# Conv and scan blocks on one core: who adds the second block's residual and output bias

## The chip, the cores and the metric

The kernel runs on one core of one Trainium2 chip. The metric is the device time of one execution in microseconds. A core has TensorE (PE, with PEld its weight loads), VectorE (DVE), ScalarE (ACT), GpSimd (POOL) and the DMA queue that SyncE (SP) issues. Each engine works through its own list of instructions in order, and they wait for one another through semaphores.

## The reference

For each of 16 images x with 192 channels and 32 x 32 = 1024 tokens:

```
x = x + L0(group_norm(x))
x = x + L1(group_norm(x))
...
def L1(x):  # a selective scan over the tokens, state 16 per channel
    proj = seq @ W_proj.T + b_proj      # x_in, delta, B, C
    y = scan(x_in, softplus(delta + dt_bias), A, B, C) + x_in * D
    return y @ W_out.T + b_out
```

L0 is a projection, a depthwise 3x3 convolution, a chunked state space product over 12 heads in 8 chunks of 128 tokens, a layer norm, a gate and an output projection. x after L0 is called x1 below. What the change touches is the last line: `out = x1 + y @ W_out.T + b_out`.

## The kernel before, in words

Channels lie on partitions. 192 channels don't fit in 128, so x1 is kept as `x1a` (channels 0 to 127, all 1024 tokens) and `x1b` (channels 128 to 191; the two halves of the tokens, 512 each, on partitions 0 to 63 and 64 to 127). Both have two buffers by the parity of the image, `par`.

The program is a series of passes, `run(b, par, scan, end, first, more)`, each of 48 steps s. In pass b the scan of image b (its second block) runs beside the first block of image b + 1. The 16 images thus take 18 passes; twelve of them in the middle are six turns of a hardware loop with two passes each. Every engine has its own `run`, which walks through the same steps and emits what falls to it; the order within a step is written out by hand.

The scan of an image has 48 units: 24 for the first half of the tokens, 24 for the second. In step s VectorE makes the scan of unit s - 1 (L1292, `hst`) and the scan's input of unit s (L1279, `wr`); ScalarE makes the decays (L993), GpSimd multiplies the states by C (L782, `hc`) and saves the last column (L785), and TensorE sums the states over a pair of units (`sum_states`, `hc` times `sel`). A unit can't be scanned before GpSimd has taken the one three earlier out of the ring. When a half is summed, ScalarE copies it out of the bank as `y1a` and `y1b`.

`finish(n, s, h, par)` then makes the output projection of half h of image n, at END_AT = (38, 10): half 0 at steps 38 to 41 of its own pass, half 1 at steps 10 to 13 of the next pass. With j = s - END_AT[h], TensorE multiplies x1a by an identity into a bank of PSUM at j = 0 and adds `wo1a` times y1a and `wo1b` times y1b onto it at j = 1; the same for x1b at j = 2 and 3. ScalarE copies the bank over x1a with the bias `boc` at j = 1 (L1013) and over x1b at j = 3 (L1018). At step 19 SyncE stores the image, after `out_ready`. x1a and x1b are overwritten in place.

What stands around it:

- Half 1, steps 10 to 13: TensorE's last of four convolutions is at step 10 (of the next image), after the identity of x1a; ScalarE copies it out at step 11 with a table load on each side. From step 13 on the chunks follow; VectorE's first attention multiply (L1158) is at step 15, behind ScalarE's exponentials (L877) and TensorE.
- Half 0, steps 36 to 44: the group norm of x1 of the next image: VectorE's statistics at step 36, TensorE's group sums at 37 and 38 (`mv,ga`, `gq,ga`), VectorE's variance (L1095) at 39 and normalise (L1099, L1100) at the start of step 40. TensorE's four projections of the second block (`xna,wt1a`) are at steps 40 to 43. At step 41 VectorE takes the statistics of the x after that (`loaded_stats`); at step 42 it makes the softplus (L1104 to L1107) behind ScalarE's part, at 43 the product u (L1257) behind ScalarE's copy of the third projection (L960), at 44 the group variance of the x after that (L1095) behind TensorE. At step 0 of the next pass it normalises that x (L1099), and TensorE's first projections wait for it.

Of the kernel before, what the change touches and what calls it, by code (L numbers as in the profile page):

```python
# [17 lines left out]
ALU = mybir.AluOpType  # L18
ACT = mybir.ActivationFunctionType
# [9 lines left out]
CB_ = C - P  # L29
# [23 lines left out]
HALF = L // 2  # L53
# [30 lines left out]
END_AT = (38, 10)  # L84
# [99 lines left out]
def build(nc, scratch, x_d, inw_d, cw_d, cb_d, dtb_d, alog0_d, d0_d, nw_d, nb_d, outw_d,  # L184
          wp_d, bp_d, alog1_d, d1_d, dtb1_d, wo_d, bo_d, out_d):
    with ExitStack() as ctx:  # L186
# [6 lines left out]
        def sig(name, per_image):  # L193
            return Signal(sem(name), per_image)

        bank = [ctx.enter_context(nc.psum_tensor(f"bank{i}", [P, 512], F32)) for i in range(8)]
# [3 lines left out]
        B_LAST = ((6, 7), (0, 1))  # L200
# [6 lines left out]
        ident = sb("ident", [P, P])  # L207
# [14 lines left out]
        wo1a = sb("wo1a", [P, C])  # L222
# [15 lines left out]
        boc = sb("boc", [P, 2])  # L238
# [167 lines left out]
        hc_ready = sig("hc_ready", UNITS)  # L406
        y_sum_ps = sig("y_sum_ps", BATCHES)
        y1_copied = sig("y1_copied", 4)
        x1_ps = sig("x1_ps", 4)
        o1_ps = sig("o1_ps", 4)  # L410
        out_ready = sig("out_ready", 4)
        stored = sig("stored", 48)
# [392 lines left out]
        def _(act):  # L805
# [198 lines left out]
                act.wait_ge(y_sum_ps.sem, y_sum_ps.at(n, HALF_BATCHES * (hf + 1)))  # L1004
                nc.scalar.copy(y1b[r, :], bank[B_YSUM][r, :]).then_inc(y1_copied.sem, 1)

            def finish(n, s, h, par):

                j = s - END_AT[h]
                t = slice(h * HALF, (h + 1) * HALF)  # L1010
                if j == 1:
                    act.wait_ge(o1_ps.sem, o1_ps.at(n, 2 * h + 1))
                    nc.scalar.activation(x1a[par][:, t], bank[B_LAST[h][0]][:, :], ACT.Identity,  # L1013
                                         bias=boc[:, 0:1]).then_inc(out_ready.sem, 1)
                if j == 3:
                    act.wait_ge(o1_ps.sem, o1_ps.at(n, 2 * h + 2))
                    r = slice(h * CB_, (h + 1) * CB_)
                    nc.scalar.activation(x1b[par][r, :], bank[B_LAST[h][1]][r, :], ACT.Identity,  # L1018
                                         bias=boc[r, 1:2]).then_inc(out_ready.sem, 1)

            def run(b, par, scan, end, first, more):
                step = Steps(act, act_steps, b + 1)
                mid_step = Steps(act, act_mid_steps, b)
                for s in range(SLOTS if scan or first else END_AT[1] + END_STEPS):
                    if scan:

                        for i in range(decays_made(s - 1) if s else 0, decays_made(s)):
                            decay(b, i, end, first)
                    if scan:
                        second_half(b, s, par, mid_step)  # L1030
                    if first:
                        first_block(b + 1, s, step, 1 - par, scan, end)
                    if scan:
                        for hf in range(2):
                            if s == hf * HU + BATCH * WIDE_BATCHES + 2:
                                copy_wide(b, hf)
                        if s == HU + 2:
                            copy_rest(b, 0)
                    if end:
                        if s == 2:  # L1040
                            copy_rest(b - 1, 1)
                        finish(b - 1, s, 1, 1 - par)
                    if scan:
                        finish(b, s, 0, par)
                assert not first or step.done == ACT_STEPS, step.done

            passes(act, run)
# [2 lines left out]
        def _(dve):  # L1050
# [231 lines left out]
            def scan_unit(n, i, prev):  # L1282
# [7 lines left out]
                if hf:  # L1290
                    dve.wait_ge(carried.sem, carried.at(n, g + 1))
                nc.vector.tensor_tensor_scan(hst[:, i % HRING, :], decay_of(i), wr[:, i % WRING, :],  # L1292
                                             carry[:, g:g + 1] if hf else 0.0, ALU.mult, ALU.add).then_inc(scanned.sem, 1)

            early = Steps(dve, dve_early_steps, 0)
            loaded_stats(0, early)
            group_deviation(0, 0, early)
# [2 lines left out]
            def run(b, par, scan, end, first, more):  # L1300
# [3 lines left out]
                for s in range(SLOTS if scan or first else END_AT[1] + END_STEPS):  # L1304
# [11 lines left out]
                                softplus_piece(b, piece, mid_step)  # L1316
                    if first:
                        first_block_later(b + 1, s, step, 1 - par, end)
                    if more and s == EARLY_AT:
                        loaded_stats(b + 2, early)  # L1320
                    if more and s == EARLY_AT + 2:
# [8 lines left out]
        def _(pe):  # L1330
# [9 lines left out]
            def mm(out, lhsT, rhs, start, stop):  # L1340
                return nc.tensor.matmul(out, lhsT, rhs, start=start, stop=stop, skip_group_check=True)  # L1341
# [273 lines left out]
            def finish(n, s, h, par):  # L1615

                j = s - END_AT[h]
                if not 0 <= j < END_STEPS:
                    return
                r = slice(h * CB_, (h + 1) * CB_)  # L1620
                t = slice(h * HALF, (h + 1) * HALF)
                m, late = divmod(j, 2)
                c = slice(m * P, C if m else P)
                o = bank[B_LAST[h][m]][r if m else slice(0, P), :]
                if not late and m:
                    mm(o, ident[r, r], x1b[par][r, :], True, False).then_inc(x1_ps.sem, 1)
                elif not late:
                    mm(o, ident[:, :], x1a[par][:, t], True, False).then_inc(x1_ps.sem, 1)
                else:

                    pe.wait_ge(x1_ps.sem, x1_ps.at(n, 2 * h + m + 1))
                    pe.wait_ge(y1_copied.sem, y1_copied.at(n, 2 * (h + 1)))
                    mm(o, wo1a[:, c], y1a[:, :], False, False)
                    mm(o, wo1b[r, c], y1b[r, :], False, True).then_inc(o1_ps.sem, 1)

            def run(b, par, scan, end, first, more):
# [82 lines left out]
```

## Time and profile before

| | |
|---|---|
| median of 3 runs | 3322.38 us (3321.34 to 3331.78) |
| span of the profiled execution, first to last instruction | 3318.1 us |
| outside the span, by the median | 4.3 us |
| TensorE, weight loads | 2745.2 us (83%), 1384.3 us (42%) |
| VectorE | 2732.5 us (82%) |
| ScalarE | 1935.1 us (58%) |
| GpSimd | 1813.3 us (55%) |
| mean granted clock of TensorE | 0.918 of 2.4 GHz |

The span runs from the first to the last instruction of one profiled execution; its own device time is not recorded, so the median of the runs stands for it, 4.3 us above the span. Busy time is an average over stages with different limits; which engine waits for which at a place is read from the timeline there.

### The profile page before, as it was taken

What the parts mean: (1) busy time and instruction counts of PE and PEld (TensorE: products, weight loads), DVE (VectorE), ACT (ScalarE), POOL (GpSimd) and SP (SyncE); (2) the same over time, 40 slices, a digit from 0 to 9 for tenths busy, and PEclk for the clock granted to TensorE, in tenths of its full rate; (3) what the DMA queues carried; (4) which work ended last, traced back from release to release, by engine and by line L of the source; (5) the groups of instructions that cost most, each with busy time, mean ns of one, the idle gap of its engine ahead of it and who ended that gap; (6) DMA issues with size and microseconds to landing.
All of it is one profiled execution on the core that took longest, in us unless ns stands there. A gap on an engine that the chain in (4) does not pass through costs nothing. (4 is left out here: it accounts for less than half of the span.)

```text
span 3318.1 us, 60972 instructions
## 1 busy us (share of the span) xinstructions
PE 2745.2 (83%) x20064; PEld 1384.3 (42%) x20064; DVE 2732.5 (82%) x4350; ACT 1935.1 (58%) x4169; POOL 1813.3 (55%) x1620
## 2 busy tenths in 40 slices
PE   2878888888888888888888888889788888888855
PEld 1444535354352634435253453535345353533510
DVE  1358979888897988889888898988889798888987
ACT  1647475574747657475664747556474755747442
POOL 2116555564655556465555655556565555646576
PEclk8989899998989989899998999989898998989966
DMA  1123141422414142141423315152231414224131
GB/s 37 41 75 95 49 141 55 135 82 75 115 51 135 60 123 95 49 136 50 127 74 101 102 45 150 39 143 74 88 105 48 140 55 138 80 68 118 45 111 55
DMA packets 107438, 290.89 MB, mean 88 GB/s; under 512 B 26605, under 2 KB 28249, under 8 KB 107097
## 3 DMA queue, kind: packets, MB, share of 16 engines
q1 hardware_dynamic: 107096, 286.70, 28.9%
q8 instruction: 170, 2.79, 0.4%
q14 instruction: 172, 1.40, 0.2%
HBM read 181.83 MB, written 39.85 MB: 67 GB/s over the span
## 5 line engine op out<-in xcount | busy, mean ns | idle before, releaser
L782 POOL TENSOR_TENSOR hc<-hst,bcrep 128x512 f32<-128x512 f32 x768 | 1185.7, 1544 | 771.7 <-DVE hst L1292 751.2
L1341 PE MATMUL bank<-hc,sel 128*32 128x512 f32 x1536 | 441.9, 660 | 158.3 <-POOL hc L782 158.3
L1292 DVE TENSOR_TENSOR_SCAN hst<-dec,wr 128x512 f32<-128x512 f32 x320 | 501.9, 1569 | 49.1 <-ACT dec L993 30.4
L1279 DVE TENSOR_TENSOR wr<-durep,bcrep 128x512 f32<-128x512 f32 x768 | 514.0, 669 | 6.0 <-DMA bcrep<-bc_rows 6.0
L993 ACT ACTIVATE bank<-durep,aneg 128x512 f32<-128x512 f32 x304 | 209.1, 689 | 439.8 <-DVE hst L1292 380.0
L877 ACT ACTIVATE ssd<-bank,ncs 128x128 f32<-128x128 f32 x1536 | 439.2, 388 | 15.4 <-PE bank L1341 14.9
L993 ACT ACTIVATE dec<-durep,aneg 128x512 f32<-128x512 f32 x464 | 332.6, 730 | 111.8 <-DVE hst L1292 91.2
L1341 PE MATMUL bank<-xna,wt0a 128*128 128x128 f32 (+2 forms) x1024 | 317.0, 402 | 40.3 <-DVE xnb L1100 32.9
L1292 DVE TENSOR_TENSOR_SCAN hst<-bank,carry,wr 128x512 f32<-128x512 f32 x240 | 307.2, 1280 | 12.2 <-ACT bank L993 0.3
L1341 PE MATMUL bank<-ssd,wcv 64*32 64x512 f32 (+1 forms) x6144 | 311.6, 549 | 0.0
L1158 DVE TENSOR_TENSOR ssd<-ssd,bank 128x1536 f32<-128x1536 f32 x128 | 224.5, 1754 | 97.4 <-PE bank L1341 56.5
L741 POOL TENSOR_TENSOR ssd<-ssd,wend 128x384 f32<-128x384 f32 x112 | 175.0, 1562 | 198.0 <-ACT ssd L929 198.0
L748 POOL TENSOR_TENSOR lrs<-lve,neghalf 128x1 f32<-128x1 f32 x128 | 92.4, 722 | 338.8 <-DVE lve L1151 338.8
L1421 PE MATMUL bank<-ident,csum 128*128 128x128 f32 x1536 | 245.4, 283 | 26.4 <-ACT ssd L877 21.2
L929 ACT COPY ssd<-bank 128x512 f32<-128x512 f32 x128 | 75.3, 588 | 305.3 <-PE bank L1436 305.3
L785 POOL COPY carry<-hst 128x1 f32<-128x1 f32 x384 | 248.7, 648 | 0.0
L1341 PEld LDWEIGHTS bank<-xna,wt0a 128*128 128x128 f32 (+1 forms) x1024 | 176.6, 205 | 169.7 <-issue 86.1
L1421 PEld LDWEIGHTS bank<-ident,csum 128*128 128x128 f32 x1536 | 170.9, 138 | 134.8 <-issue 64.2
L1341 PE MATMUL bank<-ssd,wo 128*128 128x128 f32 (+1 forms) x1536 | 215.4, 283 | 7.2 <-DVE x1b L1172 7.2
L1341 PE MATMUL bank<-ssd 128*32 128x128 f32 (+1 forms) x3296 | 213.6, 294 | 0.0
L1341 PEld LDWEIGHTS bank<-hc,sel 128*32 128x32 f32 x1536 | 58.4, 111 | 361.0 <-POOL hc L782 235.7
L1292 DVE TENSOR_TENSOR_SCAN hst<-dec,carry,wr 128x512 f32<-128x512 f32 x144 | 196.0, 1361 | 2.2
(194 smaller groups left out, 4862.7 us busy)
## 6 DMA issues: line engine op xcount, KB each, us to landing
durep<-scratch SPq DMA_DIRECT2D x192, 512.0 KB, 3.9
bcrep<-bc_rows SPq DMA_DIRECT2D x128, 512.0 KB, 4.5
ssd<-stage SPq DMA_DIRECT2D x384, 140.4 KB, 2.9
ssd<-bcst SPq DMA_DIRECT2D x128, 74.4 KB, 2.5
xa<-in_x_dram SPq DMA_DIRECT2D x16, 512.0 KB, 3.7
scratch<-u SPq DMA_DIRECT2D x32, 256.0 KB, 2.1
scratch<-delta SPq DMA_DIRECT2D x32, 256.0 KB, 2.4
out_dram<-x1a SPq DMA_DIRECT2D x16, 512.0 KB, 4.9
```

The costliest lines, as they stand in the source:

```text
L741: nc.gpsimd.tensor_tensor(xw[:, c % 2, :].rearrange("p (h d) -> p h d", d=HD), xtok[:, c % 2, 0:DI].rearrange("p (h d) -> p h d", d=HD), b ...
L748: nc.gpsimd.tensor_tensor(lrs[:, k], lve[:, k], neghalf[:, 0:1], ALU.pow).then_inc(lrs_ready.sem, 1)
L782: nc.gpsimd.tensor_tensor(hc[:, i % CRING, :], hst[:, i % HRING, :], bcrep[:, g, 1, :], ALU.mult).then_inc(hc_ready.sem, 1)
L785: nc.gpsimd.tensor_copy(carry[:, i:i + 1], hst[:, i % HRING, HALF - 1:HALF]).then_inc(carried.sem, 1)
L877: ins = nc.scalar.activation(att[:, c % 2, h, :], bank[ROW_BANKS[r]][:, k * Q:(k + 1) * Q], ACT.Exp, bias=ncs[:, c, h:h + 1])
L929: nc.scalar.copy(xtok[:, c % 2, :], bank[B_XY][:, :]).then_inc(xt_copied.sem, 1)
L993: nc.scalar.activation(decay_of(i), durep[:, j % SLOTS_DU, 0, :], ACT.Exp, scale=aneg1[:, g * NB + k:g * NB + k + 1]).then_inc(decay_ready ...
L1158: nc.vector.tensor_tensor(a, a, bc(bank[B_CBT][:, 0:Q].unsqueeze(1), [P, NH, Q]), ALU.mult).then_inc(att_ready.sem, 1)
L1279: nc.vector.tensor_tensor(wr[:, i % WRING, :], durep[:, j % SLOTS_DU, 1, :], bcrep[:, g, 0, :], ALU.mult).then_inc(w_made.sem, 1)
L1292: nc.vector.tensor_tensor_scan(hst[:, i % HRING, :], decay_of(i), wr[:, i % WRING, :], carry[:, g:g + 1] if hf else 0.0, ALU.mult, ALU.add ...
L1341: return nc.tensor.matmul(out, lhsT, rhs, start=start, stop=stop, skip_group_check=True)
L1421: nc.tensor.matmul(ps[:, k * Q:(k + 1) * Q], bc(csum[:, 0, c, h:h + 1], [P, P]), ident[:, :], start=(k == 0), stop=False, is_transpose=Tru ...
```

## The change

In the second block's output projection TensorE no longer multiplies x1 by the identity: the bank is begun by `wo1a` times y1a. ScalarE's copies with the bias go too. Instead VectorE adds the bank, the bias and x1 in one `scalar_tensor_tensor`, in place over x1a or x1b, at the same steps (j = 1 and 3), at the end of the step but ahead of `loaded_stats`. `out_ready` is raised by VectorE, `x1_ps` is gone.

```diff
--- before.py
+++ after.py
@@ -406,7 +406,6 @@
         hc_ready = sig("hc_ready", UNITS)
         y_sum_ps = sig("y_sum_ps", BATCHES)
         y1_copied = sig("y1_copied", 4)
-        x1_ps = sig("x1_ps", 4)
         o1_ps = sig("o1_ps", 4)
         out_ready = sig("out_ready", 4)
         stored = sig("stored", 48)
@@ -1004,20 +1003,6 @@
                 act.wait_ge(y_sum_ps.sem, y_sum_ps.at(n, HALF_BATCHES * (hf + 1)))
                 nc.scalar.copy(y1b[r, :], bank[B_YSUM][r, :]).then_inc(y1_copied.sem, 1)
 
-            def finish(n, s, h, par):
-
-                j = s - END_AT[h]
-                t = slice(h * HALF, (h + 1) * HALF)
-                if j == 1:
-                    act.wait_ge(o1_ps.sem, o1_ps.at(n, 2 * h + 1))
-                    nc.scalar.activation(x1a[par][:, t], bank[B_LAST[h][0]][:, :], ACT.Identity,
-                                         bias=boc[:, 0:1]).then_inc(out_ready.sem, 1)
-                if j == 3:
-                    act.wait_ge(o1_ps.sem, o1_ps.at(n, 2 * h + 2))
-                    r = slice(h * CB_, (h + 1) * CB_)
-                    nc.scalar.activation(x1b[par][r, :], bank[B_LAST[h][1]][r, :], ACT.Identity,
-                                         bias=boc[r, 1:2]).then_inc(out_ready.sem, 1)
-
             def run(b, par, scan, end, first, more):
                 step = Steps(act, act_steps, b + 1)
                 mid_step = Steps(act, act_mid_steps, b)
@@ -1039,9 +1024,6 @@
                     if end:
                         if s == 2:
                             copy_rest(b - 1, 1)
-                        finish(b - 1, s, 1, 1 - par)
-                    if scan:
-                        finish(b, s, 0, par)
                 assert not first or step.done == ACT_STEPS, step.done
 
             passes(act, run)
@@ -1292,6 +1274,20 @@
                 nc.vector.tensor_tensor_scan(hst[:, i % HRING, :], decay_of(i), wr[:, i % WRING, :],
                                              carry[:, g:g + 1] if hf else 0.0, ALU.mult, ALU.add).then_inc(scanned.sem, 1)
 
+            def finish(n, s, h, par):
+
+                j = s - END_AT[h]
+                if j == 1:
+                    t = slice(h * HALF, (h + 1) * HALF)
+                    dve.wait_ge(o1_ps.sem, o1_ps.at(n, 2 * h + 1))
+                    nc.vector.scalar_tensor_tensor(x1a[par][:, t], bank[B_LAST[h][0]][:, :], boc[:, 0:1], x1a[par][:, t],
+                                                   ALU.add, ALU.add).then_inc(out_ready.sem, 1)
+                if j == 3:
+                    r = slice(h * CB_, (h + 1) * CB_)
+                    dve.wait_ge(o1_ps.sem, o1_ps.at(n, 2 * h + 2))
+                    nc.vector.scalar_tensor_tensor(x1b[par][r, :], bank[B_LAST[h][1]][r, :], boc[r, 1:2], x1b[par][r, :],
+                                                   ALU.add, ALU.add).then_inc(out_ready.sem, 1)
+
             early = Steps(dve, dve_early_steps, 0)
             loaded_stats(0, early)
             group_deviation(0, 0, early)
@@ -1316,6 +1312,10 @@
                                 softplus_piece(b, piece, mid_step)
                     if first:
                         first_block_later(b + 1, s, step, 1 - par, end)
+                    if end:
+                        finish(b - 1, s, 1, 1 - par)
+                    if scan:
+                        finish(b, s, 0, par)
                     if more and s == EARLY_AT:
                         loaded_stats(b + 2, early)
                     if more and s == EARLY_AT + 2:
@@ -1618,19 +1618,13 @@
                 if not 0 <= j < END_STEPS:
                     return
                 r = slice(h * CB_, (h + 1) * CB_)
-                t = slice(h * HALF, (h + 1) * HALF)
                 m, late = divmod(j, 2)
                 c = slice(m * P, C if m else P)
                 o = bank[B_LAST[h][m]][r if m else slice(0, P), :]
-                if not late and m:
-                    mm(o, ident[r, r], x1b[par][r, :], True, False).then_inc(x1_ps.sem, 1)
-                elif not late:
-                    mm(o, ident[:, :], x1a[par][:, t], True, False).then_inc(x1_ps.sem, 1)
-                else:
-
-                    pe.wait_ge(x1_ps.sem, x1_ps.at(n, 2 * h + m + 1))
+                if late:
+
                     pe.wait_ge(y1_copied.sem, y1_copied.at(n, 2 * (h + 1)))
-                    mm(o, wo1a[:, c], y1a[:, :], False, False)
+                    mm(o, wo1a[:, c], y1a[:, :], True, False)
                     mm(o, wo1b[r, c], y1b[r, :], False, True).then_inc(o1_ps.sem, 1)
 
             def run(b, par, scan, end, first, more):
```

## Rows read from the trace of the kernel before

**Rows 1.** The page, head and part 1: busy us (share of the span) xinstructions

```profile
span 3318.1 us, 60972 instructions
...
PE 2745.2 (83%) x20064; PEld 1384.3 (42%) x20064; DVE 2732.5 (82%) x4350; ACT 1935.1 (58%) x4169; POOL 1813.3 (55%) x1620
```

**Rows 2.** Timeline of TensorE at h=1: start us, us, engine, line, operation

```profile
1452.06 1.90 PE L1341 MATMUL bank<-x1a,ident 128*128 128x512 f32 x2
...
1454.11 6.13 PE L1341 MATMUL bank<-ssd,wcv 64*32 64x512 f32 x96
...
1461.23 1.12 PE L1341 MATMUL bank<-y1b,wo1b 64*128 64x512 f32 x2
```

**Rows 3.** Timeline of VectorE at h=1; in brackets idle before, releaser

```profile
1458.38 2.14 DVE L1292 TENSOR_TENSOR_SCAN hst<-dec,wr 128x512 f32<-128x512 f32 x1
...
1465.88 1.23 DVE L1292 TENSOR_TENSOR_SCAN hst<-dec,wr 128x512 f32<-128x512 f32 x1 [2.00 <-ACT dec L993]
...
1472.40 1.76 DVE L1158 TENSOR_TENSOR ssd<-ssd,bank 128x1536 f32<-128x1536 f32 x1 [2.81 <-PE bank L1341]
```

**Rows 4.** Timeline of TensorE at h=0, first kind of pass

```profile
1574.78 2.05 PE L1341 MATMUL bank<-x1a,ident 128*128 128x512 f32 x2
...
1578.77 1.12 PE L1341 MATMUL bank<-y1b,wo1b 64*128 64x512 f32 x2
...
1580.80 1.98 PE L1341 MATMUL bank<-xna,wt1a 128*128 128x512 f32 x4
...
1587.74 1.07 PE L1341 MATMUL bank<-y1b,wo1b 64*64 64x512 f32 x2
```

**Rows 5.** Timeline of VectorE at h=0, first kind of pass

```profile
1576.42 0.67 DVE L1279 TENSOR_TENSOR wr<-durep,bcrep 128x512 f32<-128x512 f32 x1
1577.01 1.75 DVE L1099 TENSOR_SCALAR xna<-x1a,gm,gr 128x1024 f32<-128x1024 f32 x1
...
1582.28 0.67 DVE L1279 TENSOR_TENSOR wr<-durep,bcrep 128x512 f32<-128x512 f32 x1
...
1587.17 1.14 DVE L1104 TENSOR_SCALAR u<-ssd 128x512 f32<-128x512 f32 x1 [0.26 <-ACT ssd L970]
...
1593.58 0.69 DVE L1257 TENSOR_TENSOR u<-delta,xcm 128x512 f32<-128x512 f32 x1 [1.32 <-ACT xcm L960]
...
1598.74 0.16 DVE L1095 TENSOR_SCALAR gv<-bank 128x2 f32<-128x2 f32 x1 [1.84 <-PE bank L1341]
...
1606.23 0.88 DVE L1099 TENSOR_SCALAR xna<-xa,gm,gr 128x1024 f32<-128x1024 f32 x1 [1.45 <-issue]
```

**Rows 6.** Windows: stretch, us, PE busy, granted clock, DMA share, GB/s

```profile
1569.40:1578.70 9.30, 9.23 (x24) 0.51 0.58 187
1376.20:1386.50 10.30, 10.24 (x19) 0.50 0.22 84
```

**Rows 7.** Timeline of VectorE at h=0, second kind of pass

```profile
1392.99 0.43 DVE L1104 TENSOR_SCALAR u<-ssd 128x512 f32<-128x512 f32 x1 [2.97 <-ACT ssd L970]
...
1399.40 0.69 DVE L1257 TENSOR_TENSOR u<-delta,xcm 128x512 f32<-128x512 f32 x1 [2.03 <-ACT xcm L960]
...
1404.56 0.16 DVE L1095 TENSOR_SCALAR gv<-bank 128x2 f32<-128x2 f32 x1 [1.84 <-PE bank L1341]
```

**Rows 8.** Timeline of ScalarE: x1a copy, second kind, first and last of seven

```profile
404.40 0.69 ACT L1013 ACTIVATE x1a<-bank,boc 128x512 f32<-128x512 f32 x1 [3.81 <-PE bank L1341]
...
2952.02 0.69 ACT L1013 ACTIVATE x1a<-bank,boc 128x512 f32<-128x512 f32 x1 [3.81 <-PE bank L1341]
```

**Rows 9.** Groups of instructions, whole span: xcount | busy us, mean ns

```profile
L1341 PE MATMUL bank<-x1a,ident 128*128 128x512 f32 x64 | 64.0, 1103 | 0.0
...
L1122 DVE TENSOR_TENSOR ssd<-bank,cexp 128x384 f32<-128x384 f32 x112 | 61.4, 549 | 0.0
...
L1341 PE MATMUL bank<-x1b,ident 64*64 64x512 f32 x64 | 34.2, 614 | 0.0
...
L1107 DVE SCALAR_TENSOR_TENSOR delta<-delta,u 128x512 f32<-128x512 f32 x48 | 33.2, 692 | 1.6
```

## The prediction

> **What bounds the kernel now.** I read the page's part 1 first. TensorE and VectorE are both busy for five sixths of a span of 3318.1 us, ScalarE for 58% [rows 1]; neither of the two leaders alone sets the end, so the question is which of them waits for the other at the places that the change touches. There are two such places in a steady pass: the "h=1" finish (steps 10 to 13), where the previous image's second half leaves, and the "h=0" finish (steps 38 to 41), where the own image's first half leaves. I read each on the timeline, TensorE first and then VectorE, and looked at the brackets (what VectorE waited for).
>
> At h=1 TensorE runs identity, convolution, projections without a gap [rows 2]. VectorE does its scans ahead of it, and waits 2.00 us for a decay of ScalarE and then 2.81 us for TensorE before the first attention multiply [rows 3]. So there TensorE and ScalarE set the end and VectorE has 4.8 us to give.
>
> At h=0 the order is reversed: TensorE's group sums, its identity matmul and the projections [rows 4] interleave with VectorE's normalise, which gates the next projection, and VectorE waits only 0.26, 1.32 and 1.84 us afterwards, 3.4 in all [rows 5]. From there to the next pass's first fill VectorE is the path: its normalise at step 0 gates TensorE. TensorE starts this place at its lower level (1.2 GHz): granted clock 0.51 from 1569.4 to 1578.7 us in one pass, 0.50 from 1376.2 to 1386.5 in another [rows 6]. In passes of the second kind, where the low level lasts longer, VectorE's three waits are 2.97, 2.03 and 1.84 us, 6.8 in all [rows 7]. ScalarE's x1a copy tells the kinds apart: it waits about 3.8 us in seven of the 15 passes that prepare a next image, at 404 us first and at 2952 last [rows 8], and at least 0.8 less in the other eight.
>
> **The change, part by part.**
>
> *Removed from TensorE:* 32 identity matmuls of x1a and 32 of x1b, each recorded as two: 64.0 + 34.2 = 98 us busy [rows 9], 2.0 and 1.07 us each. *Removed from ScalarE:* 64 copies of 0.69 us [rows 8]; ScalarE is busy 58% and at h=0 it waits for the bank, so this saves waiting alone. The semaphore for x1 goes with the matmul it followed, at nothing, since both were on TensorE in order.
>
> *Added to VectorE:* 64 adds, bank + bias + x1. The trace has no such form of 512 columns out of a bank. From below, the same operation on SBUF alone takes 0.692 us; from above, a two-operand add out of a bank takes 0.549 us for 384 columns, which in proportion is 0.73 for 512 [rows 9]. I take 0.69, which is 64 x 0.69 = 44 us in all. Rows with 64 partitions cost as much as 128.
>
> *The wait that moves.* On ScalarE the wait for the projection had only a decay or a copy behind it. On VectorE it stands at the end of steps 11, 13, 39 and 41, and behind it stand the next scan, and at step 41 the three statistics of the next x; for the scans wait GpSimd and TensorE, for the statistics the next image's normalise. What each wait costs:
>
> h=0, first (step 39). VectorE is free at 1577.1 (1576.42 + 0.67) [rows 5]. Without the identity, the two projections begin where it did, at 1574.78 [rows 4], and at the low level each takes about 2.05 as the identity did: the bank is done at 1578.9. VectorE waits 1.8 and works 0.7: 2.5 late. If the clock were high it would be 1576.9, no wait. The normalise that follows took 1.75 us beside GpSimd's multiply; 2.5 us later that multiply is over and it should take the 0.88 of the other normalise in [rows 5], so 0.9 comes back: 1.6 to 1.8 late. TensorE's next projection began at 1580.80 [rows 4] since TensorE was occupied; now it waits for the normalise until about 1580.9, so nothing is gained there.
>
> h=0, second (step 41). VectorE was free at 1582.95 (1582.28 + 0.67) and is now free at 1584.7. The bank behind it was done at 1588.8 (1587.74 + 1.07) [rows 4], and is done 1.0 earlier without x1b's identity: 1587.8. VectorE waits 3.1 and works 0.7. It is then 1.8 + 3.8 = 5.6 late; the three later waits give back 3.4 [rows 5], so 2.2 us per pass reach the next image. In the other kind the projections run slower: VectorE's 2.97 against 0.26 [rows 5, 7] says they come up to 2.7 later, so its second wait is 3.1 to 5.8, taken as 4.5. It is then 1.8 + 4.5 + 0.7 = 7.0 late, of which 6.8 come back [rows 7]; a wait is not always usable in full, so I take 0.6, between 0.2 and 1.2. Sum at h=0: 8 x 2.2 + 7 x 0.6 = 22 us.
>
> h=1. The convolution starts up to 1.9 us earlier without x1a's identity [rows 2]. I take 1.0, what the identity costs at the high level, since the convolution of 6.13 us then takes over its low-level stretch. The bank was done at 1462.35 (1461.23 + 1.12) [rows 2], now at 1461.3. VectorE stands ready at 1458.3, when its next scan began [rows 3]: it waits 3.0 us and works 0.7, and at step 13 again 0.7 without a wait: 4.4. Against it stand 2.00 and 2.81 of waiting, and 0.9 because the delayed scan no longer runs beside GpSimd (2.14 against 1.23) [rows 3]: 5.7. But the other two engines do not come their whole 2.1 us earlier: ScalarE's next decays wait for the scans that are now late, and its exponentials stand behind them. I count nothing, between 1.3 saved and 0.7 lost, in 14 passes.
>
> Tail: the last image's two identities, 2.0 and 1.07 [rows 9], come out of a stretch where nothing else runs; between 0 and 3.1, taken as 1.5 saved. In the last scanning pass VectorE's adds fit beside GpSimd's multiplies.
>
> Sum: +22 + 0 - 1.5 = +20.5 us on the profiled span of 3318.1; some 4 us lie around it, as the median of the runs is 3322.4, and nothing in the change touches these. 3322.4 + 20.5 = 3343.
>
> **A rule set against it.** VectorE is busy 82% and ScalarE 58% [rows 1]. The Trainium skill, Perfetto Trace Analysis, section Optimizing Scalar/DVE Operations, advises to move work from a saturated VectorE to ScalarE; this change goes the other way. By that rule alone all of the added work would show, the third rival below; the brackets say instead that part of it falls into waits that VectorE had anyway, and that the new waits matter more than the work.
>
> **The rivals.**
>
> 1. *VectorE's waits take everything in, and TensorE's time comes back* (faster). The place is h=1 and h=0 alike; the price is x1a's and x1b's identity at the high level, 2 x 1.07 in 14 passes, 30 us, and 1.5 at the tail: 3291. It decides itself where VectorE arrives: the bank would have to be done by 1458.4 and by 1584.7. For it: VectorE's 2.00 and 2.81 us wait at h=1. Against it: the bank comes 3 us later than that at both.
>
> 2. *The clock is at its high level when the first h=0 projections run* (no difference). TensorE's busy pattern ahead of it changes, and [rows 6] shows that the level differs from pass to pass there. Then step 39 has no wait: 0.7 instead of 2.5 late, the projections follow earlier, and VectorE ends some 0.3 us ahead of the mean of both kinds, 14 x 0.3 = 4, with the tail 5: 3317. Against it: both kinds are low there.
>
> 3. *VectorE is the bound everywhere* (slower still): 44 us come on top, less the tail: 3365. For it: 82% busy. Against it: brackets of 4.8 us at h=1.
>
> 4. *TensorE stays at its low level longer* (slowest). With 98 us of work gone TensorE idles beside the normalise, and the second pair of projections at step 41 runs low: 2.05 instead of 1.07 each, 2.0 us per pass more in the second wait, with nothing left to cover it: 15 x 2.0 = 30 on top of 3343, 3373. For it: the second kind of pass, low until 1386.5. The Trainium skill, TensorE: Matmul & The Clock Gate, section What's actually happening, has the throttled state as the default that activity releases; by it, less activity right after the gap would hold the low level longer. Against it: the projections at step 40 follow within 2 us.
>
> **How the numbers follow.** Chances: my forecast 0.50 (own range 3332 to 3358), rival 1 0.10, rival 2 0.17, rival 3 0.12, rival 4 0.11. A difference of 0.3% (10 us) is about what a measurement of this kernel tells from none. Slower: 0.50 + 0.12 + 0.11, less 0.03 for the forecast's low end: 0.70. Within 0.3%: 0.17 and that 0.03: 0.20. Faster: 0.10. The range runs from rival 2, 3314, to rival 4, 3374; it leaves out rival 1 and a little above.
>
> **What the profile after would show.** Right: the added operation at 0.69 us with an idle bracket that names TensorE, near 3 us at h=1's first and h=0's second, near 2 at h=0's first; the three waits behind it at steps 42 to 44 gone or nearly so; the waits for the decay and before the attention multiply at h=1 smaller; the normalise of x1a near 0.9 us. Wrong: brackets under 1 us on the added operation (rivals 1 and 2), the old waits still there behind it (then delay was carried by something else), a mean granted clock clearly below before's (rival 4).

## The result, and the profile after

The changed kernel takes 3407.9 us (median of 4 runs, 3404.8 to 3411.5), the kernel before 3321.9 us on the same chips: a ratio of 1.0254, 95% interval 1.0236 to 1.0272. It is slower by 86 us. The forecast was 3343, its range 3314 to 3374: the sign is as forecast, the size is four times as large.

The page's head and part 1 after, against [rows 1]:

```profile
span 3408.2 us, 60685 instructions
...
PE 2765.6 (81%) x19936; PEld 1386.1 (41%) x19936; DVE 2783.4 (82%) x4414; ACT 1895.3 (56%) x4105; POOL 1809.4 (53%) x1620
```

VectorE gained 51 us of work, ScalarE lost 40. TensorE issues 128 matmuls less and is still busy for 20 us more: it ran longer at its lower level (mean granted clock 0.893, before 0.918). The groups of the added operation, whole span (xcount | busy us, mean ns | idle before, releaser):

```profile
L1283 DVE SCALAR_TENSOR_TENSOR x1a<-bank,boc,x1a 128x512 f32<-128x512 f32 x32 | 24.0, 750 | 83.3 <-PE bank L1341 83.3
L1288 DVE SCALAR_TENSOR_TENSOR x1b<-bank,boc,x1b 64x512 f32<-64x512 f32 x32 | 24.0, 750 | 72.0 <-PE bank L1341 71.5
```

48 us of adds bring 155 us of waiting for TensorE. VectorE at h=0 in a typical pass, to be laid beside [rows 5, 7]:

```profile
1616.65 0.75 DVE L1283 SCALAR_TENSOR_TENSOR x1a<-bank,boc,x1a 128x512 f32<-128x512 f32 x1 [1.79 <-PE bank L1341]
1617.32 0.80 DVE L1081 TENSOR_SCALAR xna<-x1a,gm,gr 128x1024 f32<-128x1024 f32 x1
...
1626.75 0.74 DVE L1288 SCALAR_TENSOR_TENSOR x1b<-bank,boc,x1b 64x512 f32<-64x512 f32 x1 [4.44 <-PE bank L1341]
...
1631.36 1.49 DVE L1086 TENSOR_SCALAR u<-ssd 128x512 f32<-128x512 f32 x1
...
1637.65 0.83 DVE L1239 TENSOR_TENSOR u<-delta,xcm 128x512 f32<-128x512 f32 x1 [0.85 <-ACT xcm L959]
...
1641.02 0.15 DVE L1077 TENSOR_SCALAR gv<-bank 128x2 f32<-128x2 f32 x1
...
1649.29 0.81 DVE L1081 TENSOR_SCALAR xna<-xa,gm,gr 128x1024 f32<-128x1024 f32 x1 [2.32 <-issue]
```

Two new waits stand there, 1.79 and 4.44 us; of the three old ones (softplus, product u, group variance) only 0.85 us is left; the wait ahead of the last row grew from 1.45 to 2.32. Of the 14 passes that have adds and prepare a further x, only five have that last wait, each the second pass of a turn of the hardware loop. TensorE beside it, against [rows 4], and its granted clock (stretch, length, TensorE busy, clock, DMA share, GB/s):

```profile
1614.54 2.07 PE L1341 MATMUL bank<-y1b,wo1b 64*128 64x512 f32 x2
...
1618.63 3.06 PE L1341 MATMUL bank<-xna,wt1a 128*128 128x512 f32 x4 [0.17 <-DVE xnb L1082]
...
1625.64 1.07 PE L1341 MATMUL bank<-y1b,wo1b 64*64 64x512 f32 x2
```

```profile
1609.50:1618.60 9.10, 8.96 (x20) 0.50 0.36 117
1618.60:1621.60 3.00, 2.97 (x4) 0.63 0.00 0
```

The same four matmuls that took 1.98 us in [rows 4] take 3.06: the lower level lasts into the next image's projection. VectorE and TensorE at h=1, for [rows 2, 3]:

```profile
1496.73 0.75 DVE L1283 SCALAR_TENSOR_TENSOR x1a<-bank,boc,x1a 128x512 f32<-128x512 f32 x1 [3.31 <-PE bank L1341]
...
1502.02 0.76 DVE L1288 SCALAR_TENSOR_TENSOR x1b<-bank,boc,x1b 64x512 f32<-64x512 f32 x1
...
1506.47 1.69 DVE L1261 TENSOR_TENSOR wr<-durep,bcrep 128x512 f32<-128x512 f32 x1
1508.24 1.75 DVE L1140 TENSOR_TENSOR ssd<-ssd,bank 128x1536 f32<-128x1536 f32 x1
...
1514.16 0.87 DVE L1112 SCALAR_TENSOR_TENSOR ydx<-xs,dcol,bank 128x128 f32<-128x128 f32 x3 [2.00 <-PE bank L1341]
```

```profile
1487.51 7.08 PE L1341 MATMUL bank<-ssd,wcv 64*32 64x512 f32 x96
...
1495.57 1.12 PE L1341 MATMUL bank<-y1b,wo1b 64*128 64x512 f32 x2
...
1507.11 0.65 PE L1421 MATMUL bank<-ident,csum 128*128 128x128 f32 x4 [2.21 <-ACT ssd L876]
```

Both old waits of [rows 3] are gone, and one of 3.31 us has come. From the add to the attention product VectorE does not stand still for more than 0.2 us at a time.

To place the loss I cut VectorE's timeline at two marks in each of the 15 passes: the statistics of x1b (step 36) to the next image's normalise of xa (step 0), called h=0, and from there to step 36 again, called h=1. Means: 37.1 and 158.2 us before, 40.5 and 160.7 after. So h=0 costs 3.33 us a pass (50 us in all), h=1 and what follows it 2.5 (38 us). The first of the 15 passes has no added operation and loses nothing, so the other 14 lose 3.6 and 2.7. What stands behind the last mark adds 4.4, what stands ahead of the first gives 2.1 back: 90 us, which is the difference of the two spans.

### The profile page after: what moved, and what is told of

It reads as the page before. It is cut to its first block and busy times, and to the rows that moved or that the text cites. A ratio compares the mean times of both kernels' runs of the same rounds, so it can differ in the third digit from the quotient of the medians.

```text
span 3408.2 us, 60685 instructions
## 1 busy us (share of the span) xinstructions
PE 2765.6 (81%) x19936; PEld 1386.1 (41%) x19936; DVE 2783.4 (82%) x4414; ACT 1895.3 (56%) x4105; POOL 1809.4 (53%) x1620
## 5 line engine op out<-in xcount | busy, mean ns | idle before, releaser
L1341 PE MATMUL bank<-hc,sel 128*32 128x512 f32 x1536 | 478.0, 706 | 171.4 <-POOL hc L781 144.6
L1261 DVE TENSOR_TENSOR wr<-durep,bcrep 128x512 f32<-128x512 f32 x768 | 528.2, 688 | 5.5 <-DMA bcrep<-bc_rows 5.5
L1341 PE MATMUL bank<-ssd,wcv 64*32 64x512 f32 (+1 forms) x6144 | 329.1, 574 | 0.0
L784 POOL COPY carry<-hst 128x1 f32<-128x1 f32 x384 | 241.5, 629 | 0.0
L1341 PE MATMUL bank<-ssd 128*32 128x128 f32 (+1 forms) x3296 | 225.3, 306 | 0.0
L1341 PEld LDWEIGHTS bank<-ssd,wo 128*128 128x128 f32 (+1 forms) x1536 | 180.8, 167 | 45.2 <-DVE x1b L1154 22.0
```

What stands on the lines that cost most here:

```text
L784: nc.gpsimd.tensor_copy(carry[:, i:i + 1], hst[:, i % HRING, HALF - 1:HALF]).then_inc(carried.sem, 1)
L1261: nc.vector.tensor_tensor(wr[:, i % WRING, :], durep[:, j % SLOTS_DU, 1, :], bcrep[:, g, 0, :], ALU.mult).then_inc(w_made.sem, 1)
```

## The experiments

Theory V: the new waits and what stands behind them in VectorE's list. Theory W: the added work. Theory C: TensorE loses its clock level when the identities go, and that costs the time. Each run was timed against the kernel before; "h=0" and "h=1" in the table are the two stretches above.

| kernel | us | ratio, 95% | h=0 | h=1 |
|---|---|---|---|---|
| before | 3321.9 | 1 | 37.1 | 158.2 |
| changed | 3407.9 | 1.0236 to 1.0272 | 40.5 | 160.7 |
| e1_h0_only | 3386.6 | 1.0160 to 1.0219 | 40.7 | 158.9 |
| e2_h1_only | 3365.4 | 1.0078 to 1.0156 | 37.8 | 160.3 |
| e3_late | 3298.6 | 0.9898 to 0.9950 | 36.2 | 157.7 |
| e4_ident_dve | 3465.4 | 1.0345 to 1.0470 | 43.8 | 161.6 |
| e5_late_ident | 3330.5 | 1.0019 to 1.0054 | 36.5 | 159.3 |
| e6_eight_columns | 3383.9 | 1.0174 to 1.0211 | 39.6 | 159.8 |
| e7_copies_first | 3411.2 | 1.0251 to 1.0291 | 40.8 | 160.5 |
| e8_stats_first | 3384.0 | 1.0169 to 1.0207 | 38.5 | 160.8 |
| e9_h0_late | 3331.1 | 1.0019 to 1.0048 | 35.9 | 160.2 |
| e10_h1_late | 3369.5 | 1.0117 to 1.0172 | 40.5 | 157.7 |
| e11_h0_second_late | 3347.9 | 1.0050 to 1.0106 | 36.3 | 160.9 |
| e12_later_h1 | 3346.3 | 1.0047 to 1.0100 | 35.9 | 161.2 |
| e13_exps_first | 3411.2 | 1.0251 to 1.0292 | 40.9 | 160.1 |
| e14_late_14 | 3298.5 | 0.9909 to 0.9945 | 35.9 | 158.1 |
| e15_late_16 | 3299.4 | 0.9923 to 0.9957 | 35.9 | 158.0 |

**One half alone.** The identities, the copies and the adds of one half are put back as before, the other half is as changed. VectorE's part of the edit for half 0 alone:

```diff
...
-                    if end:
-                        finish(b - 1, s, 1, 1 - par)
                     if scan:
                         finish(b, s, 0, par)
...
```

> Half 0 as changed (no identities, VectorE adds at steps 39 and 41), half 1 as in the kernel before (identities on TensorE, ScalarE's copies). Theory V, VectorE's new waits and what stands behind them in order: half 0 carries its own share, which the segments of the two traces put at 3.3 us in each of the 15 passes of the loop, so about +50 us and 3365 to 3380 us. Theory W, the added work on VectorE (64 adds of 0.75 us, 32 of them here): +24 us, 3346 us. Theory C, TensorE loses its clock level at half 1 because the identities are gone there: half 1 has its identities, so 3330 us or less.

> The mirror of the run on half 0: half 1 as changed (VectorE adds at steps 9 and 11 of the next pass), half 0 as in the kernel before. Theory V: the 2.5 us per pass that the segments show from the normalise in half 1 to the next pass, 3350 to 3360 us. Theory W: 32 adds of 0.75 us, 3346 us. Theory C: all of the low clock at half 1 is here, 3350 to 3360 us, with the granted clock under 0.9 in the convolution and in the stretch around the sixth projection of half 1 as in the changed kernel. V and C are told apart by the clock rows here and by the run that moves the adds.

Measured: half 0 alone costs 65 us, half 1 alone 44 (both against the median of the kernel before in the table), together more than the 86 of both at once. (Half 1's adds stand at steps 11 and 13; the expectation has them at 9 and 11.) Each is above W's 24. Each shows mainly in its own stretch: h=0 +3.6 us in e1, h=1 +2.1 in e2. Theory C in the form that the expectation gives it, a loss at half 1 alone, is out: half 1 has its identities in e1, and 65 us are lost. Whether half 0's own missing identities cost the time is decided by the runs that keep them out and move the adds, e3 and e9.

**The adds moved behind the waits.** Same identities gone, same 64 adds:

```diff
+LATE_AT = (43, 15)
...
+                    if end and s == (LATE_AT[1] if scan else END_AT[1] + END_STEPS - 1):
+                        finish(b - 1, 1, 1 - par)
+                    if scan and s == LATE_AT[0]:
+                        finish(b, 0, par)
                     if first:
                         first_block_later(b + 1, s, step, 1 - par, end)
-                    if end:
-                        finish(b - 1, s, 1, 1 - par)
-                    if scan:
-                        finish(b, s, 0, par)
```

> The whole change, but with VectorE's adds moved to where the projection's bank is long ready: both of half 0 at step 43, ahead of the product u, both of half 1 at step 15, ahead of its attention product (step 13 where no pass follows). Identities are gone and the added work is the same. Theory V: the waits are gone, what is left is at most the work, 3295 to 3325 us. Theory W: the work is all still there, about +48 us, 3370 us. Theory C: TensorE still lacks the identities, so half 1 still loses its level, about 3345 us.

Measured: 3298.6 us, 109 less than the changed kernel and 23 less than the kernel before. The groups of the adds in that run, and its head and part 1:

```profile
L1286 DVE SCALAR_TENSOR_TENSOR x1b<-bank,boc,x1b 64x512 f32<-64x512 f32 x32 | 23.8, 745 | 3.5 <-PE bank L1339 3.0
L1282 DVE SCALAR_TENSOR_TENSOR x1a<-bank,boc,x1a 128x512 f32<-128x512 f32 x32 | 23.8, 743 | 8.2 <-PE bank L1339 8.2
```

```profile
span 3297.1 us, 60685 instructions
...
PE 2723.4 (83%) x19936; PEld 1370.5 (42%) x19936; DVE 2778.9 (84%) x4414; ACT 1895.0 (57%) x4105; POOL 1818.1 (55%) x1620
```

The adds take the same 48 us, the 155 us of waiting ahead of them are 12. W and C fall: VectorE's work is all there, the mean granted clock is 0.902, below the kernel before, and the kernel is the faster one.

**Identities kept, VectorE evicts.** A copy with bias at the places of the change, identities as before. The first of the two copies:

```diff
...
+                    nc.vector.tensor_scalar(x1a[par][:, t], bank[B_LAST[h][0]][:, :], boc[:, 0:1], None, ALU.add).then_inc(out_ready.sem, 1)
...
```

> Identity matmuls kept on TensorE as in the kernel before; only the copies out of the bank, with the output bias, are moved from ScalarE to VectorE at the places where the change has its adds. Theory V: the waits are the same as in the changed kernel or longer by an identity, 3400 to 3440 us. Theory W: about +40 to 48 us, 3370 us. Theory C: TensorE has its identities, 3322 to 3330 us.

Measured: 3465 us, 57 above the changed kernel. With the identities ahead of the projections VectorE's waits are longer still, 203 us in all where the changed kernel has 155. C predicted the opposite.

**What the late adds gain.** e3 with the identities issued into a bank that is then overwritten. TensorE's part of the edit:

```diff
...
+                if not late and m:
+                    mm(o, ident[r, r], x1b[par][r, :], True, False)
+                elif not late:
+                    mm(o, ident[:, :], x1a[par][:, t], True, False)
+                else:
...
```

> The run with the adds late (steps 43 and 15), with one thing put back: TensorE's identity matmuls are issued in their old places, into the bank that the projection then overwrites, so they cost their time and change nothing. It asks where the 24 us come from by which the late adds beat the kernel before. If they come from TensorE's freed time (98 us busy, 2.0 and 1.07 us at each place): 3320 us or more. If they come from ScalarE's 64 copies being gone: 3298 to 3305 us. In between: both.

Measured: 3330.5. The identities are worth 32 us of the 98 that they keep TensorE busy. Against the kernel before this run has ScalarE's copies gone and VectorE's adds in their place: 6 to 18 us slower by the interval. So 48 us of added work cost about 12 where they wait for next to nothing, with whatever ScalarE's missing copies give back counted in.

**Work taken out, waits kept.**

> The changed kernel, but each of the 64 adds works on the first 8 of its 512 columns: the residual and bias of the second block are left out for the other columns. The waits, their places and what stands behind them stay. Theory W, the added work: the adds shrink from 0.75 to about 0.1 us, 40 us less, 3368 us. Theory V, the waits: the next thing waits for the same bank, only the work behind the wait is shorter; what follows the first wait comes 0.65 us earlier and then waits for the same projections, so 10 to 25 us less, 3383 to 3398 us.

The first of the two adds:

```diff
...
-                    nc.vector.scalar_tensor_tensor(x1a[par][:, t], bank[B_LAST[h][0]][:, :], boc[:, 0:1], x1a[par][:, t],
+                    nc.vector.scalar_tensor_tensor(x1a[par][:, t][:, 0:8], bank[B_LAST[h][0]][:, 0:8], boc[:, 0:1], x1a[par][:, t][:, 0:8],
...
```

```profile
L1283 DVE SCALAR_TENSOR_TENSOR x1a<-bank,boc,x1a 128x8 f32<-128x8 f32 x32 | 7.2, 225 | 82.3 <-PE bank L1341 82.3
L1288 DVE SCALAR_TENSOR_TENSOR x1b<-bank,boc,x1b 64x8 f32<-64x8 f32 x32 | 7.2, 225 | 73.9 <-PE bank L1341 73.4
```

Measured: 24 us less. The add shrank by 0.52 us, 34 us in all, and the waiting stayed at 156. So 62 of the 86 us are there with next to no work in the adds.

**ScalarE's order at h=0.** Seeing the 0.85 us wait of u for ScalarE's xcm copy, I thought that ScalarE's copies, which stand behind decays that wait for VectorE's late scans, kept the old waits from absorbing the delay:

```diff
+                    copies_first = 42 <= s <= 44
-                    if scan:
+                    if scan and not copies_first:
...
+                    if scan and copies_first:
+                        for i in range(decays_made(s - 1), decays_made(s)):
+                            decay(b, i, end, first)
```

> The changed kernel, with ScalarE's decays of steps 42 to 44 put behind its copies of the same steps (the BC copy and the xcm copies), which in the changed kernel stand behind a decay that waits for VectorE's late scan. If that order is why the three later waits of VectorE move along with its delay and do not absorb it: 1 to 2 us less per pass, 3380 to 3395 us. If ScalarE's order does not matter there: 3408 us within 8. If the decays, now later, make the scans late: more than 3415 us.

Measured: 3411, no difference. VectorE in that run:

```profile
1618.79 0.80 DVE L1085 TENSOR_SCALAR xna<-x1a,gm,gr 128x1024 f32<-128x1024 f32 x1
...
1638.19 1.75 DVE L1243 TENSOR_TENSOR u<-delta,xcm 128x512 f32<-128x512 f32 x1
...
1642.49 0.15 DVE L1081 TENSOR_SCALAR gv<-bank 128x2 f32<-128x2 f32 x1
```

The wait of u is gone as meant, but u now takes 1.75 us and not 0.83, and the group variance comes 23.70 us after the normalise, as in the changed kernel (1641.02 - 1617.32). Without the wait u runs beside GpSimd's multiply. My explanation fell: behind the second wait VectorE had no slack left that ScalarE could have given back.

**ScalarE's order at h=1.** The same edit for other steps, exponentials ahead of decays:

```diff
-                    copies_first = 42 <= s <= 44
+                    copies_first = 11 <= s <= 15
```

> The changed kernel, with ScalarE's decays of steps 11 to 15 put behind its exponentials of the same steps. In the changed kernel one of these decays waits 1.29 us for VectorE's late scan and one 1.28 us for a load, and TensorE behind them 1.34 and 1.99 us for the exponentials. If that order carries half 1's loss: 15 to 40 us less, 3368 to 3393 us. If it is VectorE's own list (a wait of 3.3 to 4.4 us and 1.5 us of adds against what it had to give): 3408 us within 8. If the later decays make the scans late: more.

```profile
1703.36 0.75 DVE L1287 SCALAR_TENSOR_TENSOR x1a<-bank,boc,x1a 128x512 f32<-128x512 f32 x1 [4.41 <-PE bank L1345]
...
1714.82 1.75 DVE L1144 TENSOR_TENSOR ssd<-ssd,bank 128x1536 f32<-128x1536 f32 x1
```

Measured: 3411, no difference. From the add to the attention product it is 11.46 us; in the changed kernel 11.51 (1508.24 - 1496.73). That stretch is VectorE's own list: two adds and four scans with their products.

**The wait filled.** Only the order of VectorE's instructions at step 41 differs:

```diff
+                    if more and s == EARLY_AT:
+                        loaded_stats(b + 2, early)
                     if end:
                         finish(b - 1, s, 1, 1 - par)
                     if scan:
                         finish(b, s, 0, par)
-                    if more and s == EARLY_AT:
-                        loaded_stats(b + 2, early)
```

> The changed kernel, with the three statistics of the next x ahead of the wait of step 41 and not behind it, so that 4.4 us of waiting are filled with work that has to be done anyway. Theory V: 1.5 to 2 us less per pass, 3378 to 3388 us. Theory W: the same work in another order, 3408 us. If TensorE's group means are not what the next image waits for, also 3408 us.

```profile
1614.31 0.74 DVE L1288 SCALAR_TENSOR_TENSOR x1b<-bank,boc,x1b 64x512 f32<-64x512 f32 x1 [2.02 <-PE bank L1341]
```

Measured: 24 us less. The second wait is 2.02 us and not 4.44, by the 2.2 us of statistics that now stand ahead of it.

**Which wait.** The adds of one half, or one add, moved as in e3, the rest as changed. For half 0 (for half 1 it is the other of the two lines of e3, for the second add alone `j == 3` becomes step 43):

```diff
+                    if scan and s == LATE_AT[0]:
+                        finish_late(b, 0, par)
                     if first:
                         first_block_later(b + 1, s, step, 1 - par, end)
                     if end:
                         finish(b - 1, s, 1, 1 - par)
-                    if scan:
-                        finish(b, s, 0, par)
```

> The changed kernel with the adds of half 0 alone moved to step 43; half 1 adds where the change has them. Theory V: what half 0 costs goes and its part of the late run's gain comes, by the segments from step 36 to the next pass's first normalise 4.3 us in each of 15 passes, 64 us: 3344 us, and what is left over the kernel before is half 1's. Theory that the loss of one half is mainly brought on by the other (the two halves of the change, run alone, cost 64 and 42 us, together more than both at once): half 0 removed takes less than 45 us away, over 3363 us.

> The mirror: the adds of half 1 alone moved to step 15, ahead of its attention product; half 0 adds where the change has them. Theory V: 3.0 us in each pass by the segments, 45 us less: 3363 us. Theory C for this half (TensorE's lost clock level comes from the identity that is gone, not from what VectorE's wait holds up): the loss at half 1 stays, 3400 us or more.

> The changed kernel with only the second add of half 0 (x1b, step 41, behind a wait of 4.4 us) moved to step 43; the first add of half 0, with its wait of 1.8 us ahead of the normalise, stays, and half 1 as well. If the second wait carries half 0's loss, as the prediction's terms have it (4.4 + 0.7 against 1.8 + 0.7 less 0.9): 35 to 45 us less, 3363 to 3373 us. If the first wait, which holds up the normalise and with it the projections, carries it: 15 us less at most, over 3393 us.

Measured: half 0 late 77 us less, half 1 late 38 less, both 109 (e3). The second add of half 0 alone gives 60 of half 0's 77, where 35 to 45 were expected; the first, whose wait is only 1.79 us, the other 17. In e9 h=0 is 35.9, less than in the kernel before, with half 0's identities out: Theory C falls for that half too. In e10 h=1 is back to 157.7: half 1's loss goes with its wait, though its identity stays out.

**How far the adds can be moved.** Half 1's adds at step 18, 14 and 16 instead of 15:

```diff
-LATE_AT = (43, 15)
+LATE_AT = (43, 18)
```

> The run with the adds late, with half 1's two adds moved on from step 15 to step 18, where VectorE waits 2.39 us for TensorE between a scan and the next skip product. If the 1.5 us of adds at step 15 lie on the path (TensorE waits 1.65 us for VectorE's copy behind that attention product): up to 1.5 us less per pass, 3276 to 3290 us. If TensorE, which must not write the two banks before the adds have read them, is held up in turn: the same or more, 3298 to 3315 us.

> The run with the adds late, with half 1's adds at step 14 and not 15. No wait for the bank is left there either, only what stands behind the adds differs, a scan more. 3299 us within 8 if only the wait counts; 1 us per pass more, 3313 us, if the scan that is delayed holds up the decay behind it.

> The run with the adds late, with half 1's adds at step 16. If TensorE's next write to these banks stands behind step 16 there is no cost: 3299 us within 8, or up to 15 us less since the attention product no longer stands behind the adds. If it is held up already there: 3310 to 3345 us.

Measured: 3298.5 and 3299.4 at steps 14 and 16, the same as at 15, and 48 us worse at step 18, beyond both expectations for that run. TensorE's waits in e12 (us in total, times, longest) show the price:

```profile
PE bank L1433 <- DVE x1b L1286: 96.5, 14, 7.0
```

TensorE needs the bank for x's transposes of the next chunk and waits 6.9 us a pass until the add has read it. The place for the adds is between the end of the projection and that transpose.

## Why the prediction was wrong

It named the right mechanism, a wait in VectorE's list, and sized what follows it far too small: mainly it let the old waits give back nearly all of the delay, at h=0 and at h=1, and they did not. By its own steps:

*The add's cost.* 0.69 us forecast, 0.75 measured: 4 us in all. *The first wait at h=0*: 1.8 forecast, 1.79 or 1.88 measured; the normalise 0.88 forecast, 0.80 measured. These hold.

*The second wait at h=0* failed in the first kind of pass: 3.1 forecast, 4.2 to 4.8 measured in all but the first, which has 5.1. The forecast let TensorE's projection of the next image run 1.98 us as in [rows 4]; it ran 3.06, in part at the lower level. That is a part of rival 4, which had a chance of 0.11; the second pair of output projections, which rival 4 has run low, took 1.07 us each as before. The granted clock was 0.50, the 1.2 GHz level, from 1609.5 to 1618.6 us, after TensorE had waited 3.28 us for VectorE's statistics. The Trainium skill, TensorE: Matmul & The Clock Gate, section What's actually happening, takes the throttled state as the default that activity releases. The trace agrees in that the 0.50 stands behind that wait; the kernel before falls at the same place too (0.51, [rows 6]), so the wait alone does not tell why the level now lasts longer. In this every pass is now like the second kind: that first projection took 1.98 us in eight of 15 passes before and 2.50 to 3.78 in seven, and takes 2.82 to 3.75 in all 15 after.

*The give-back* missed by less, but at every place. In the first kind the three waits gave 2.6 of the 3.4, in the second 6.0 of the 6.8, since 0.85 is left. What the sum did not have is work that grows when a wait goes: the softplus row took 1.14 us [rows 5] or 0.43 [rows 7] behind a wait; it takes 1.49 right behind a scan and its product, beside GpSimd's multiply of that scan's result (1630.94 to 1632.57 us). The loop's edge took another 0.87 in the pass shown (2.32 less 1.45, [rows 5]). So 1.6 late after the normalise and 5.15 from the second wait and add make 6.75; a first-kind pass, less 2.6, plus 0.87 and 0.35, should lose 5.4, and the seven between the marks lose 5.3 on average; a second-kind pass, less 6.0 and plus 1.06, 1.8, and loses 1.8. The forecast had 2.2 and 0.6: "+22" was 50 in these 14 passes, and its fifteenth pass is in the last stretch, below.

*h=1*, counted as nothing, is the largest miss: 38 us. The wait itself was nearly right: 3.2 to 3.3 us in ten of 14 passes, 4.4 to 4.5 in three and 1.6 in one, against 3.0; the convolution takes 7.08 us and not 6.13 [rows 2], and the forecast had allowed 0.9 for that. The 0.9 that the delayed scan was to give back did not come: from VectorE's readiness to the attention product the work without the adds is 10.0 us where it was 9.2 (14.02 less 4.81 of waits, [rows 3]); the last product ahead of the attention product now begins inside GpSimd's multiply and takes 1.69 us, where one that begins ahead of the multiply takes 0.67 [rows 5]. So instead of -1.3 it is 3.31 + 1.51 + 0.8 - 4.81 = +0.8 up to that product. The next one then follows 8.89 us later and not 7.66, with TensorE 2.00 us late for the skip product and not 0.77. e10 shows that all of it goes when the wait goes.

*The tail.* Of the 4.4 lost behind the last mark, by the starts of VectorE's scans, 3.2 is the fifteenth pass's h=0, for which the sum had 2.2, and 0.9 the last image's own h=0, which it put at nothing since the adds would "fit beside GpSimd's multiplies". From the last scan to the end, where the sum has 1.5 saved, 0.3 is lost: without the identities the last two projections ran 1.97 us each and not 1.07.

*Rival 2* took from [rows 6] that the clock level differs from pass to pass; the two rows, 0.51 and 0.50, show the same level. Its sum gives 3317, and the range names 3314 for it.

*Rival 3*, VectorE the bound everywhere, gave 3365 at 44 us. The work alone is not what costs: about 12 us when late, 24 by e6 when behind the waits. The rule of the Trainium skill set against the change in the prediction (Perfetto Trace Analysis, section Optimizing Scalar/DVE Operations) speaks of load; e3 has VectorE at 84% and is 23 us faster than the kernel before, so load did not decide. The same section has VectorE and GpSimd share a read port; the longer softplus row and products beside GpSimd fit that, and no run here tells a port from another cause.

Why an absorbed wait still costs is settled only in part. e7 and e13 show that ScalarE's order has no say, e8 that filling the wait does.

TensorE's longer low level can be told apart from the waits by the first projection of the next image in e3 (identities gone, adds late) and in e5 (identities back, adds late):

```profile
1570.98 3.61 PE L1339 MATMUL bank<-xna,wt1a 128*128 128x512 f32 x4
```

```profile
1590.28 1.98 PE L1339 MATMUL bank<-xna,wt1a 128*128 128x512 f32 x4
```

In e3 it takes 3.12 to 3.78 us in all 15 passes, though no add waits there, and in e5 1.98 in eleven of 15. So with the adds late the longer level comes from the missing identities, and e3 is the faster kernel all the same. Its h=0 is 36.2 us, with 36.5 in e5: the slow projection costs nothing that shows where no wait of VectorE's stands behind it. In the changed kernel the second wait does, and 1.1 of its 4.4 us is that projection (3.06 less 1.98). (In e4, with the identities in place and the waits too, ten of 15 passes have 3.62 to 3.72, so the waits can bring it on as well.) The lower mean granted clock, which the prediction gave as the sign of rival 4, came (0.893), but it came in the faster kernel too (0.902), so by itself it does not mark the loss.

## What to carry to other kernels

When an operation moves to another engine, look first at where its wait will stand in that engine's list: here the same edit, with 48 us of added work and the identities gone, cost 86 us with the adds at one place and gained 23 with them a few steps later. Waits further down are no account to draw on in full: work that no longer stands behind a wait meets other work that the wait had kept it from. Move such an operation to a step where its input is long ready, and ahead of the next write to the bank it reads.

## What the runs showed of the hardware that was not expected

The add out of a bank hardly shrinks with its columns at the lower end: 225 ns for 8 columns (e6) against 750 for 512. It takes 750 with 64 partitions as with 128.

The product u and the softplus row, fp32 operations of VectorE on SBUF, end a fixed time after GpSimd's multiply where they begin while it runs, however early they begin. The multiplies that the product u meets in the changed kernel and in e7:

```profile
1636.38 1.55 POOL L781 TENSOR_TENSOR hc<-hst,bcrep 128x512 f32<-128x512 f32 x1 [3.81 <-DVE hst L1274]
```

```profile
1637.85 1.54 POOL L781 TENSOR_TENSOR hc<-hst,bcrep 128x512 f32<-128x512 f32 x1 [3.81 <-DVE hst L1278]
```

u ends 0.55 us behind the multiply's end in both (1638.48 and 1639.94), and so it does, within 0.01 us, in every pass of these two runs in which it begins inside the multiply. u takes 0.69 us alone [rows 5], 0.83 where it begins late in the multiply and 1.75 where it begins early. The softplus row ends 0.28 us behind the multiply: 0.43 alone [rows 7], 1.14 [rows 5] and 1.49 beside it. A product that begins 0.25 us ahead of the multiply keeps its 0.67 (1576.42 in [rows 5], the multiply at 1576.67). So a wait of 0.85 us ahead of u was worth nothing: with it gone, u ended at the same time after the normalise.
